# A six-layer decoder block on eight cores: 128-column relative products, sliced weight loads, and the last expert sums on VectorE

## The diff under test

1. The embedding windows are laid out by POOL as 16 ready blocks of 128 columns for each of queries and keys, so a round has 16 matmuls with 128 stationary columns rather than 32 with 64. The tile that held 127 columns per part now holds 16 x 128. It lies over the sampling tables, whose clearing now waits for the last round.
2. The first pack is loaded with the identity first, the inputs in two halves, and the rest of the pack after them. The spread matrix and packs 3 and 4 are loaded after the last round, the packs in slices of 400 columns, each awaited before the next is issued.
3. The ranks of the last layer's experts move from POOL (5 operations) to VectorE (3). For tiles 5 to 7 the sum of the experts moves from POOL to VectorE, fused with the multiplication by the gates.
4. The scheduler's COST, ARRIVES, LEAD and DEFER are other numbers, so the order of the steps and the banks change on every engine.

```diff
+SUMMED_BY_POOL = 5
+REACH = S + SPAN - 1
-STACK_TILES = (("emb_q", 2 * WIN), ("emb_k", 2 * WIN), ("rows_q", WIN), ("rows_k", WIN), ("bias_q", HP), ("bias_k", H16), ("pick_q", 32), ("pick_k", 32),
+def slices(pack, width):
+
+    columns = sum(w for _, _, w in PACKS[pack])
+    return [(pack, at, min(at + width, columns)) for at in range(0, columns, width)]
+
+
+LATE_LOADS = [("spread", 0, 20 * P)] + slices(3, 400) + slices(4, 400)
+LAST_LOAD = {pack: n for n, (pack, _, _) in enumerate(LATE_LOADS)}
+STACK_TILES = (("rows_q", REACH), ("rows_k", REACH), ("bias_q", HP), ("bias_k", H16), ("pick_q", 32), ("pick_k", 32),
...
-    ("f1_p", DVE, ["f1_exp"]), ("f1_rank", POOL, ["f1_p"]), ("f1_gates", DVE, ["f1_rank"]),
+    ("f1_p", DVE, ["f1_exp"]), ("f1_rank", DVE, ["f1_p"]), ("f1_gates", DVE, ["f1_rank"]),
...
-    ("f1_y", PE, ["f1_rank"], "S f1_y"), ("f1_mix", DVE, ["f1_y", "f1_gates"]),
+    ("f1_y", PE, ["f1_p"], "S f1_y"), ("f1_mix", DVE, ["f1_y", "f1_gates"]),
...
+    for n, (pack, _, _) in enumerate(LATE_LOADS):
+        put("w_load", n, SP, [("w_load", n - 1)] if n else [("r_ca", ROUNDS - 1)])
...
-    put("w_table", 0, POOL, [("w_zero", 0)])
-    put("w_table", 1, POOL, [("r", ROUNDS - 1), ("w_offc", 0), ("w_upc", 0), ("p_skc", GROUPS - 1), ("p_sqc", GROUPS - 1)])
+    put("w_table", 0, POOL, [("w_zero", 0), ("r", ROUNDS - 1)])
+    put("w_table", 1, POOL, [("r", ROUNDS - 1), ("w_offc", 0), ("p_skc", GROUPS - 1), ("p_sqc", GROUPS - 1)])
...
-LEAD = 5107
+LEAD = 3061
...
-        emb = [W[name].rearrange("k (e n) -> k e n", e=2) for name in ("emb_q", "emb_k")]
+        emb = [flat[:, w * SPAN * P:(w + 1) * SPAN * P] for w in range(2)]
...
-                sp.dma_start(x_all[:, :, :], x_t.rearrange("t p d -> p t d")).then_inc(x_loaded, 16)
-                sp.dma_start(packs[0][:, :], A["pack0"][:, 0:packs[0].shape[1]]).then_inc(pack_loaded[0], 16)
...
+                sp.dma_start(packs[0][:, 0:P], A["pack0"][:, 0:P]).then_inc(ident_loaded, 16)
+                for h in range(HALVES):
+                    sp.dma_start(x_all[:, 4 * h:4 * h + 4, :], x_t[4 * h:4 * h + 4].rearrange("t p d -> p t d")).then_inc(x_loaded[h], 16)
+                sp.dma_start(packs[0][:, P:], A["pack0"][:, P:packs[0].shape[1]]).then_inc(pack_loaded[0], 16)
...
-                sp.wait_ge(*done("p_skc", 0))
                 sp.dma_start(packs[2][:, :], A["pack2"]).then_inc(pack_loaded[2], 16)
-                sp.dma_start(spread_w[:, :], A["spread"]).then_inc(spread_loaded, 16)
-                for n, before in ((3, ("r_ca", 0)), (4, ("r_ca", 3))):
-                    sp.wait_ge(*done(*before))
-                    sp.dma_start(packs[n][:, :], A[f"pack{n}"]).then_inc(pack_loaded[n], 16)
+                sp.dma_start(c_in, ctx_t.rearrange("t p d -> p t d")).then_inc(c_loaded, 16)
...
-                        for p, r in on_partition_halves():
-                            for j in range(GROUPS):
-                                a = CH * g + i
-                                at = SPAN * j + a
-                                rows = slice(32 * j, 32 * j + 32)
-                                mm = pe.matmul(round_bank(n, j)[r, i * P:(i + 1) * P], emb[w][rows, p, S - 1 - at:2 * S - 1 - at],
-                                               (queries, keys)[w][rows, a], start=True, stop=True)
-                                if i == CH - 1:
-                                    mm.then_inc(filled(round_use(j), n)[0], 1)
+                        for j in range(GROUPS):
+                            a = CH * g + i
+                            rows = slice(32 * j, 32 * j + 32)
+                            mm = pe.matmul(round_bank(n, j)[:, i * P:(i + 1) * P], emb[w][rows, (SPAN - 1 - a) * P:(SPAN - a) * P],
+                                           (queries, keys)[w][rows, a], start=True, stop=True)
+                            if i == CH - 1:
+                                mm.then_inc(filled(round_use(j), n)[0], 1)
...
+                    if t < SUMMED_BY_POOL:
+                        dve.tensor_tensor(gated[t], y, spread(gates[t], 2, D), ALU.mult).then_inc(did["f1_mix"], 1)
+                        return
+                    written = [0, 0]
+                    for e in range(E):
+                        i = e % 2
+                        total = gated[t][:, i, :]
+                        if e > 1:
+                            dve.wait_ge(dve_step, written[i])
+                        if e == 1:
+                            ins = dve.tensor_scalar(total, y[:, 1, :], gates[t][:, 1:2], None, ALU.mult)
+                        else:
+                            ins = dve.scalar_tensor_tensor(out=total, in0=y[:, e, :], scalar=gates[t][:, e:e + 1],
+                                                           in1=total if e else x[t], op0=ALU.mult, op1=ALU.add)
...
+                    by_part = emb[w].rearrange("k (a e n) -> k a e n", a=SPAN, e=2)
                     for e in range(2):
-                        ins = pool.tensor_scalar(emb[w][:, e, :], W[("rows_q", "rows_k")[w]], W["emb_part"][:, e:e + 1], None,
-                                                 ALU.mult)
+                        ins = pool.tensor_scalar(by_part[:, :, e, :], sliding(W[("rows_q", "rows_k")[w]], S), W["emb_part"][:, e:e + 1],
+                                                 None, ALU.mult)
```

More of the change, by code:

```diff
@@ L203, in all_steps @@
     put("w_offc", 0, DVE, [("w_off", 0), ("w_cnc", 0)])
-    put("w_down", 0, PE, [], "M w_down")
+    put("w_down", 0, PE, [("w_load", LAST_LOAD[3])], "M w_down")
     put("w_downc", 0, ACTE, [("w_down", 0)])
@@ L208, in all_steps @@
     for n in range(2):
-        put("w_bx", n, POOL, [("w_half", 0)])
+        put("w_bx", n, POOL, [("w_half", 0)] + ([("w_load", LAST_LOAD[4])] if n else []))
         put("w_bv", n, PE, [("w_bx", n)], "M w_bv")
@@ L233, in all_steps @@
         steps[("a2_xb", t)][2].append(("w_boc", 1))
+        if t == TILES // 2 - 1:
+            steps[("g0_samc0", t)][2].append(("w_up", 0))
         if t >= TILES // 2:
@@ L242, in all_steps @@
         steps[("f0_lg", t)][2].append(("w_cnc", 0))
+        steps[("f0_h", t)][2].append(("w_load", LAST_LOAD[3]))
+        steps[("a1_q", t)][2].append(("w_load", LAST_LOAD[3]))
+        steps[("a2_k", t)][2].append(("w_load", LAST_LOAD[4]))
+        steps[("g0_eq0", t)][2].append(("w_load", 0))
+    for t in range(SUMMED_BY_POOL, TILES):
+        engine, _, needs, takes = steps[("f1_mix", t)]
+        steps[("f1_mix", t)] = (engine, COST["f1_mix_all"], needs, takes)
+        del steps[("f1_sum", t)]
+        steps[("f1_add", t)][2].remove(("f1_sum", t))
+        steps[("f1_add", t)][2].append(("f1_mix", t))
     return steps
@@ L308 @@
-ARRIVES = {"w_down": 24000, "w_half": 12000, "p_xT": 6600, "p_sq": 7000, "p_sk": 9500, "p_sel": 8200, "p_wide": 6000, "p_emb": 8500, "w_len": 13000, "c_xT": 11500, "a0_xb": 13000, "a0_v": 13000, "w_qT": 17000}
+    "p_xT": (879, 1061), "p_qk": (859, 1023), "p_sq": (863, 1037), "p_bias": (239, 399), "p_sk": (1725, 1966),
+    "r": (1150, 1300), "rt": (873, 1037), "a0_s": (1024, 1094), "w_lenT": (214, 283), "a0_v": (361, 452),
+    "w_qT": (202, 273), "a0_pT1": (437, 600), "a0_pT0": (437, 600), "w_cnT": (133, 223), "w_off": (572, 642),
[11 rows of a table added]
@@ new lines @@
+    "p_sqc": (598, 682), "w_len": (5255, 5340), "r_cb": (1203, 1288), "a0_vc": (610, 554), "w_cn": (1240, 1325),
[6 rows of a table added]
+    "f1_add": (742, 828), "p_xTc": (476, 586), "p_own": (577, 687), "p_skc": (1033, 1143), "r_ca": (959, 1073),
[13 rows of a table added]
+    "w_zero": (5304, 5337), "w_css": (515, 557), "w_table": (1439, 1474), "a0_qm": (571, 612), "a0_sub": (2286, 2326),
[5 rows of a table added]
+    "a2_k": (232, 387), "w_down": (182, 272), "w_downc": (157, 263), "w_up": (1037, 1127), "w_upc": (482, 592),
+    "a0_lift": (1141, 1216), "a0_max": (1126, 1206), "a2_lift": (1130, 1213), "a2_max": (1126, 1207),
@@ new lines @@
+    "a2_sub": (2282, 2325), "f1_y": (1796, 1886), "f1_mix": (1130, 1217), "w_bx": (824, 859), "w_bv": (211, 281),
+    "w_bvc": (159, 266), "w_bo": (232, 387), "w_boc": (194, 281), "f1_sum": (3258, 3277), "f1_mix_all": (2387, 2475),
+    "w_load": (150, 2500),
+}
+ARRIVES = {"w_half": 11000, "p_sq": 7600, "p_sk": 9500, "p_sel": 7600, "p_wide": 0, "p_emb": 9000, "w_len": 12500,
+           "c_xT": 15500, "a0_xb": 11000, "a0_v": 11000, "w_qT": 14000, ("w_bx", 1): 42000, ("p_xT", 0): 4600,
+           ("p_xT", 1): 5400, "p_qk": 7600, "w_cnc": 14000}
@@ L313, with arrival @@
 }
+def arrival(step):
+    return ARRIVES.get(step, ARRIVES.get(step[0], 0))
 def schedule():
@@ L338, in schedule @@
     done, missing = {}, {k: len(v[2]) for k, v in steps.items()}
-    ready = {k: ARRIVES.get(k[0], 0) for k in steps if not missing[k]}
+    ready = {k: arrival(k) for k in steps if not missing[k]}
     held = [[] for _ in range(BANKS)]
@@ L387, in schedule @@
             if not missing[u]:
```

(123 more changed lines are left out.)

13 lines of the change are left out of this document (1 added, 12 removed), and 125 rows, old and new, of tables (COST, DEFER).

## What the kernel has to compute

```python
dist_idx = pos_l - pos_r + M - 1
pos_emb = dist_emb[dist_idx]                              # 64 x 64 x 8
rel_q = jnp.einsum('bhld,lrd->bhlr', q, pos_emb)
rel_k = jnp.einsum('bhrd,lrd->bhlr', k, pos_emb)
scores = (scores + rel_q + rel_k) / jnp.sqrt(jnp.asarray(D, scores.dtype))
```

```python
p = jax.nn.softmax(scores, axis=-1)
_, topk_idx = jax.lax.top_k(p, K)
...
y = jnp.einsum('bsd,edf->bsef', x, expert_W) + expert_b
out = jnp.einsum('bsef,bse->bsf', y, comb) / K
```

## The kernel as it stood

| | |
|---|---|
| time, median of 3 runs (lowest to highest) | 347.36 us (346.72 to 351.27) |
| the profiled execution's own time | 347.69 us |
| its span (slowest core; all cores 339.9 to 345.8) | 345.8 us |
| TensorE matmuls busy | 293.9 us, 85% |
| VectorE busy | 257.7 us, 75% |
| ScalarE busy | 240.4 us, 70% |
| GpSimd (POOL) busy | 223.5 us, 65% |
| chain that ended last: PE, DVE, POOL, issue | 39%, 26%, 15%, 9% |
| weight load packs, the two late ones | 1378.0 KB and 969.0 KB |

### Its profile

One profiled execution on the slowest core, in us unless ns is written; L12 is line 12 of the kernel. 1 busy time (PEld: TensorE's weight loads), 2 busy tenths in 40 slices (PEclk: granted clock), 3 DMA queues, 4 the chain that ended last, 5 costly groups with the idle time before them and its releaser, 6 DMA issues.

```text
span 345.8 us, 13517 instructions; the slowest of 8 cores (339.9 to 345.8 us)
## 1 busy us (share of the span) xinstructions
PE 293.9 (85%) x5247; PEld 233.2 (67%) x5247; DVE 257.7 (75%) x735; ACT 240.4 (70%) x628; POOL 223.5 (65%) x478
## 2 busy tenths in 40 slices
PE   1996899998888797969899998899898998889470
PEld 1595766976777785948887987788785865555320
DVE  1634539999963777896777899989999999876570
ACT  1253486888989778779989999897979646443111
POOL 1840026998556647850783575778875889897886
PEclk9999899999999968787999999999999999958785
DMA  7234300120010001010120010000000000000000
GB/s 150 70 119 165 119 4 2 33 62 2 14 39 4 4 4 47 4 48 2 47 48 6 3 37 15 3 4 3 2 2 1 10 3 3 14 2 0 1 17 23
DMA packets 11095, 9.80 MB, mean 28 GB/s; under 512 B 1145, under 2 KB 10441, under 8 KB 10906
## 3 DMA queue, kind: packets, MB, share of 16 engines
q1 hardware_dynamic: 11034, 8.94, 9.4%
HBM read 5.29 MB, written 0.52 MB: 17 GB/s over the span
## 4 chain that ended last, share of the span: by engine, by line
PE 39%; DVE 26%; POOL 15%; issue 9%; DMA 4%; ACT 4%; SPq 2%; POOLq 0%; DVEq 0%; ACTq 0%
PE banks L1024 6%; PE banks L765 5%; POOL rstd L1784 3%; PE banks L908 2%; DMA arena<-arena 2%; PE banks L746 2%; PE banks L881 2%; DVE rmax L1468 2%; SPq L677 2%; PE banks L1085 2%; DMA pack<-in_pack 2%; PE banks L1009 2%; DVE mix L1584 2%; PE banks L778 2%; PE banks L858 2%
## 5 line engine op out<-in xcount | busy, mean ns | idle before, releaser
L1282 ACT ACTIVATE arena<-banks 128x512 bf16<-128x512 f32 x80 | 44.1, 606 | 6.3 <-DMA arena<-arena 4.1
L1024 PE MATMUL banks<-arena 128*64 128x64 bf16 x1920 | 40.3, 201 | 5.8 <-issue 3.7
L1024 PEld LDWEIGHTS banks<-arena 128*64 128x64 bf16 x1920 | 36.7, 116 | 10.3 <-issue 7.9
L1795 POOL TENSOR_TENSOR slab<-slab,rmax 128x256 f32<-128x256 f32 x64 | 37.2, 615 | 2.2 <-DVE rmax L1468 2.2
L1229 ACT ACTIVATE x<-hbuf,mv,rstd 128x128 f32<-128x128 f32 x48 | 23.8, 499 | 19.8 <-POOL mv L1788 19.3
L1783 POOL TENSOR_SCALAR rstd<-mv 128x1 f32<-128x1 f32 x56 | 12.3, 220 | 36.8 <-DVE mv L1492 33.8
L1784 POOL TENSOR_TENSOR rstd<-rstd,mhalf 128x1 f32<-128x1 f32 x56 | 31.5, 563 | 4.7
L1807 POOL TENSOR_TENSOR arena<-slab,hbuf 128x320 f32<-128x320 f32 x32 | 26.6, 863 | 9.8 <-ACT slab L1291 9.6
L1291 ACT COPY slab<-banks 128x320 f32<-128x320 f32 x64 | 26.6, 438 | 6.9 <-PE banks L1024 6.1
L1819 POOL TENSOR_TENSOR arena<-slab,mix 128x320 f32<-128x320 f32 x32 | 23.6, 775 | 11.8 <-DVE mix L1599 11.7
L1225 ACT COPY slab<-banks 128x512 f32<-128x512 f32 x40 | 22.7, 590 | 6.2 <-PE banks L891 6.1
(11 more groups left out here) (244 smaller groups left out, 808.4 us busy)
## 6 DMA issues: line engine op xcount, KB each, us to landing
arena<-arena SPq DMA_DIRECT2D x16, 96.0 KB
arena<-arena SPq DMA_DIRECT2D x16, 94.5 KB
pack<-in_pack SPq DMA_DIRECT2D x1, 1378.0 KB, 7.1
pack<-in_pack SPq DMA_DIRECT2D x1, 969.0 KB, 5.0
pack<-in_pack SPq DMA_DIRECT2D x1, 568.5 KB, 5.5
x<-in_x SPq DMA_DIRECT2D x1, 512.0 KB, 6.1
slab<-in_ctx SPq DMA_DIRECT2D x1, 512.0 KB, 6.4
out<-x SPq DMA_DIRECT2D x8, 64.0 KB, 1.6
```

Of the source, the lines that this page charges most:

```text
L1024: mm = pe.matmul(ps[b * S:(b + 1) * S, k * 64:(k + 1) * 64], onehot[t][:, n % 4 * NK + k, b * S:(b + 1) * S], rhs, start=(part == 0), stop ...
L1282: act.activation(onehot[t][:, at:at + 4, :].rearrange("p n q -> p (n q)"), ps, ACT.Relu).then_inc(did[f"g0_hot{u}"], 1)
L1795: ins = pool.tensor_tensor(by_head[:, at], by_head[:, at], spread(rmax[t][:, at], 2, S), ALU.subtract)
```

## Expected

TensorE paced the relative rounds, and VectorE's copies were to take over at 1.29 us a round. Savings of 10 (rounds) + 1 (first loads) + 5 (end) = 16 us gave 331 us; 2 us back made 333, range 325 to 341.

## Measured

Change in run time: +1.4%.

The changed kernel takes 352.49 us (median of 4 runs, 350.56 to 354.85) against 347.19 us before in the same comparison. The ratio is 1.0143 with a 95% interval of [1.0097, 1.0189]: slower by 1.4%, less than 2% but clear of noise. The forecast was 333 us. Medians are over all runs, and the ratios leave out executions that a lower granted clock of some cores made clearly longer.

What follows compares the result with a forecast made beforehand.

Steps and rivals of the forecast that it cites:

- The end: Tail: without VectorE's 3.71 us wait for POOL's last sum, about 2.6 us go, plus some 2.5 us in the chain before.
- The rounds: Eight relative rounds: halved matmuls need about 1.0 us each, VectorE's copies pace them at about 1.33; 20.8 us become 10.6.
- The stalls: Relative rounds: 3.66 us idle with only issue named, beside a 9.55 us load; none expected with loads behind the last round.
- The first loads: Kernel start: first transposes wait until 7.52 us; identity and half of x come 2 us earlier, counted as 1 us.
- the 11 predicted: Start of the kernel up to the first scores: 10 us from the rounds and 1 us from the first loads.
- subtracted 2 us: Whole kernel: 2 us given back for newly computed orders and about 8 us added to VectorE, busy 46.41 of 50 us.
- The order computed anew: All engines' orders are computed anew; with the added VectorE work, 2 us given back.
- the strongest way to a slower kernel: Tile work: new order and added VectorE work stretch its 250 us by some 8%, ending at 350 us; chance of slower 0.04.

## Afterwards

### Why the prediction was wrong

Outright: the change gains at its start and loses more in two other places, the end on VectorE and the new order of steps. In the order of the kernel before, the start alone (split first loads and 128-column blocks) took 339.85 us against 346.3, a gain of 6.5 us. The end alone (ranks and three sums of experts on VectorE) took 351.99 us against 346.6, a loss of 5.4 us where the prediction credited 5 us; the ranks are the costly part, as moved alone they took the kernel from 346.3 to 353.7 us. The new order costs about 6 us more, read on cores of like clock.

**The sum.** By medians of the slowest core: 347.2 us before; minus 6.5 for the start; plus 5.4 for the end; plus 2.9 for the sliced late loads (with whole ones the changed kernel took 349.6 us); the remaining 3.5 us to 352.5 fall to the new order, if the parts add. The medians come from different comparisons, whose kernel before took 346.3 to 347.2 us. The run that should test the addition, all parts in the old order, took 350.8 us, but four to six of its cores had a mean clock of 0.84 to 0.87 in every run, and no other kernel here shows that in all its runs. So its time says neither that the end costs 11.0 us (350.8 against 339.85) nor that the new order gains 1.2 us (350.8 against 349.6). On the cores with a mean clock of 0.93 to 0.95, medians over all runs, the parts do add:

| kernel | span, us |
|---|---|
| before | 342.4 |
| start only | 336.7 |
| end only | 346.0 |
| start and end, old order | 340.0 |
| the same in the new order | 345.8 |
| the same with sliced late loads: the changed kernel | 346.7 |

The start gains 5.7 us, the end costs 3.3 to 3.6, the new order 5.8 and the slices 0.9. The fourth row rests on 10 cores only. Why so many cores had the lower clock in that combination is open.

**The rounds: right in sign, wrong in mechanism.** The prediction took 1.97 us for a round, halved it to 1.0 us because the matmuls are halved, and let VectorE's copies set a pace of 1.33 us. The 1.97 us were misread, since the 7.87 us behind them held 3.8 rounds and not four. An undisturbed round stayed as long as it was: 1.75 to 1.78 us from the first round to the second before, 1.77 to 1.81 us after. With half of the stationary columns a round took 1.84 us, with half of the moving columns 1.15 us. So the moving columns set it, and the 64-column halves had run side by side before. Of the 10 us expected, 5.3 us came on the slowest cores (20.8 us became 15.5 us with the start alone): 3.7 us are idle time that went, and 1.6 us the slower rounds around it.

**The stalls: gone, and the cause given is one of two.** The prediction put them down to the loads beside the rounds. With the new order and the late loads moved back beside the rounds, TensorE stood 0.7 to 1.7 us with nothing but issue named on each of the eight cores; with the loads behind the rounds it did so on one core, for 0.53 us. But in the old order, with the 128-column blocks and whole loads beside the rounds, there was one such stop of 0.80 us between the rounds of one core, and one just before the rounds of two more (0.73 and 1.00 us), where the kernel before had 2.8 to 5.4 us on each. What changed there is half the instructions in the rounds and other details of the start; which of them counts is not shown.

**The first loads: about right.** I counted 1 us; by medians of the eight cores the rounds began 1.4 us earlier in the old order, and 3.75 us earlier on the slowest core of each (20.07 against 23.82 us). At the first scores the start gained 7.7 us by the same medians, against the 11 predicted. In the changed kernel 5.0 us of it were left.

**The end: the step that failed most.** I read VectorE's wait of 3.71 us for POOL at the last tile as the price of the end on POOL, and credited 5 us for moving it. The wait did go. But the credit was taken from the last tile, and the ranks were moved for all eight. In the run with only the ranks moved they run from 260 to 336 us, where before VectorE was busy 18.7 to 18.9 of 20 us until 290 us and 16.0 of 20 us up to 310 us, and I weighed them against a window before that, 200 to 250 us. For this load and for the new order together I subtracted 2 us. The size of the load was known (about 8 us, measured 9.4 for the ranks and 12 with the sums); the mistake was to price it far below its size on an engine with little idle time. It cost 7.4 us for the ranks alone. Besides, in the same run, the operations took 0.22 us beside an idle POOL and 0.50 to 0.77 us beside POOL's sums at one tile; by their medians of 0.23 to 0.29 us this is a small part. In the Trainium skill, "SBUF — State Buffer", section "Who interferes with whom", a VectorE instruction with two SBUF inputs contends with a GpSimd instruction that reads SBUF; the trace agrees, with 0.22 against 0.77 us for the same operation.

**The order computed anew: priced at next to nothing.** The prediction named it, with the added VectorE work, as the strongest way to a slower kernel, at 350 us, with 4 chances in 100. About that time came, though from other sizes: on the slowest cores the work behind the first scores grew from 295.5 to 304.1 us, by 3% and not by the 8% named. With all parts and whole late loads in both, the first sampling product comes at 79.8 to 80.9 us in the old order (the four cores at a clock of 0.94) and at 87.0 to 89.2 us in the new one (all eight cores), and about 6 us are left at the end. The order also ties the parts together: with the ranks and sums put back on POOL inside it the kernel took 361.1 us.

**The slices.** Not priced at all. They share one queue with the stores of the sampling tables, the last one landed at 82 us, and a bias step that needs it stood in TensorE's fixed order for 2.3 us. With whole loads the changed kernel took 349.6 us against 352.5, and by the ratios and the cores of like clock the gain is smaller, 2 and 0.9 us.

### What to carry to other kernels

Before halving the number of small matmuls, ask whether they already run side by side: compare the time of a group with the number that the array holds at once, and change the moving columns in a probe. A wait at the last tile shows what one tile can gain; the cost of moving an operation counts for every tile, and on an engine with little idle time it can be most of the operation's length (7.4 us for 9.4 us of added work here). Where the order of steps is computed from the costs, put each part into the old order once: here that showed a gain of 6.5 us inside a change that lost 5. And look at each core's clock before subtracting two runs: here it hid a cost of about 6 us.

### What was not expected of the hardware

- Sixteen fp32 matmuls with 128 moving columns on four row groups took 1.84 us with 64 stationary columns and 1.90 us with 128; with 64 moving columns 1.15 us. Thirty-two with 64 stationary columns took no longer than sixteen with 128.
- A VectorE operation with two SBUF inputs of 128x64 took 0.22 us beside an idle POOL and up to 0.77 us beside POOL's additions.
- With bulk loads beside them, small matmuls stood up to 3.8 us with nothing but issue named in the kernel before (64 records a round), and up to 1.7 us with 32 records a round. Why is not shown.
- The kernel with all parts in the old order was granted a mean clock of 0.84 to 0.87 (between the two levels of 1.2 and 2.4 GHz) on four to six cores in each run; the one with only the start changed kept 0.93 to 0.97 on all. No run here says which difference between the two brings it about.
